# A bidirectional LSTM encoder and decoder: one order of work for both halves of the encoder, and a forget gate in PSUM

**Profiler page.** One profiled execution on the slowest core, in us unless ns is written; L12 is line 12 of the kernel. 1 busy time (PEld: TensorE's weight loads), 2 busy tenths in 40 slices (PEclk: granted clock), 3 DMA queues, 4 the chain that ended last, 5 costly groups with the idle time before them and its releaser, 6 DMA issues.

```text
span 1806.3 us, 78360 instructions
## 1 busy us (share of the span) xinstructions
PE 1549.5 (86%) x25216; PEld 1291.5 (72%) x25216; DVE 1444.7 (80%) x10012; ACT 1093.4 (61%) x8720; POOL 257.4 (14%) x337
## 2 busy tenths in 40 slices
PE   6999999999877777777767888888888888888887
PEld 5888888888666666666656777777777777777776
DVE  6999999999788888888876777777777777777776
ACT  5777777777666666666654455455554545545453
POOL 4222222222000000000001111111111111111111
PEclk7555555555555555555555555555555555555555
DMA  4111111111000000000000000000000000000000
GB/s 120 39 39 39 39 39 39 40 42 37 3 1 0 0 0 0 0 0 0 0 1 3 2 2 3 2 3 2 2 3 2 2 3 2 3 2 2 3 2 4
DMA packets 17737, 23.81 MB, mean 13 GB/s; under 512 B 12709, under 2 KB 12710, under 8 KB 17702
## 3 DMA queue, kind: packets, MB, share of 16 engines
q0 software_dynamic: 5120, 18.88, 3.7%
q1 hardware_dynamic: 12582, 4.50, 1.0%
HBM read 21.27 MB, written 2.10 MB: 13 GB/s over the span
## 4 chain that ended last, share of the span: by engine, by line
issue 30%; PE 29%; DVE 26%; POOL 8%; ACT 6%; DVEq 0%; DMA 0%; POOLq 0%; ACTq 0%
PE z_igo_f L570 11%; POOL ex L375 6%; PE z_f_f L570 5%; PE z_igo_b L570 5%; DVE gfcf L991 4%; ACT gff L391 4%; PE pB L570 4%; DVE pB L1000 3%; DVE pA L1000 3%; DVE hhif L1006 3%; PE pA L642 2%; POOL rstd L373 2%; DVE gfcb L991 2%; DVE csf L1000 1%; DVE csb L1000 1%
## 5 line engine op out<-in xcount | busy, mean ns | idle before, releaser
L570 PEld LDWEIGHTS z_igo_f<-hhif,hi 128*128 128x128 f16 x3072 | 222.4, 105 | 319.3 <-DVE hhif L1006 313.6
L570 PE MATMUL z_igo_f<-hhif,hi 128*128 128x16 f16 x3072 | 310.8, 182 | 140.4 <-DVE hhif L1006 129.6
L391 ACT ACTIVATE gff<-z_f_f 128x16 f32<-128x16 f32 x1024 | 187.5, 183 | 370.6 <-PE z_f_f L570 367.8
L570 PE MATMUL z_igo_f<-hhif,lo 128*128 128x16 f16 x3072 | 287.8, 174 | 0.0
L570 PE MATMUL z_igo_f<-hlof,hi 128*128 128x16 f16 x3072 | 233.0, 174 | 0.0
L570 PEld LDWEIGHTS z_igo_f<-hhif,lo 128*128 128x128 f16 x3072 | 230.8, 109 | 0.0
L991 DVE TENSOR_TENSOR gfcf<-gff,z_f_b 128x16 f32<-128x16 f32 x512 | 87.9, 172 | 153.7 <-ACT gff L391 147.2
L570 PE MATMUL z_f_f<-hlof,hi 128*128 128x16 f16 x1024 | 195.0, 190 | 0.0
L402 ACT ACTIVATE gof<-z_igo_f 128x16 f32<-128x16 f32 x1024 | 194.6, 190 | 0.0
L393 ACT ACTIVATE gif<-z_igo_f 128x16 f32<-128x16 f32 x1024 | 189.8, 185 | 0.0
L394 ACT ACTIVATE gfcf<-z_igo_f 128x16 f32<-128x16 f32 x1024 | 184.4, 180 | 0.0
(11 more groups left out here) (253 smaller groups left out, 6393.2 us busy)
## 6 DMA issues: line engine op xcount, KB each, us to landing
out_h<-yout SPq DMA_DIRECT2D x64, 32.0 KB
rows<-in_table,idx_c POOLq DMA_INDIRECT x58, 3.6
raw<-in_L_attn_Wd SPq DMA_DIRECT2D x2, 256.0 KB, 3.4
raw<-in_L_attn_Uf SPq DMA_DIRECT2D x1, 256.0 KB
raw<-in_L_attn_Ub SPq DMA_DIRECT2D x1, 256.0 KB
raw<-in_L_attn_Wf SPq DMA_DIRECT2D x2, 128.0 KB
raw<-in_L_attn_Wb SPq DMA_DIRECT2D x2, 128.0 KB
raw<-in_L_attn_Ud SPq DMA_DIRECT2D x1, 256.0 KB, 2.6
```

What stands on the lines that cost most here:

```text
L391: a.activation(gf[d][:], z_f[d][:, k * B:(k + 1) * B], ACT.Sigmoid, scale=1 / S).then_inc(af_, 1)
L570: return nc.tensor.matmul(o, l, r, start=start, stop=True, skip_group_check=True)
```

**Timings so far.**

| what | before |
| --- | --- |
| median of 3 runs (lowest, highest) | 1808.14 us (1807.84, 1809.61) |
| the profiled execution's own time | 1808.19 us |
| its span | 1806.3 us |
| busy in the span: TensorE, VectorE, ScalarE, GpSimd | 86%, 80%, 61%, 14% |
| first half of the encoder, 200 to 300 us: TensorE, VectorE, ScalarE busy | 98.35, 93.78, 77.10 us |
| second half, 700 to 800 us | 77.90, 81.75, 67.02 us |
| decoder, 1200 to 1400 us | 172.73, 149.10, 100.85 us |
| TensorE idle ahead of a step, second half (weight loads, at 701.39 us) | 0.58 us |
| first half, one f32 transpose; ScalarE copy of 256 columns; VectorE low part of 128 columns | 0.48; 0.40; 0.28 us |

**Reference program.**

```python
gathered = emb[clip(x[..., None] + offsets, 0, INP_SIZE - 1)]      # 16 x 512 x 9 x 64
h = einsum('btkh,ohk->bto', gathered, W) + b
xn = layernorm(h)
def step(carry, xw):                                               # 16 sequences, H = 128
    h, c = carry
    i, f, g, o = split(xw + h @ U, 4)
    c = sigmoid(f) * c + sigmoid(i) * tanh(g)
    h = sigmoid(o) * tanh(c)
    return (h, c), h
h_fwd, h_bwd = lstm(xn @ Wf + bf, Uf), lstm(xn @ Wb + bb, Ub, reverse=True)
dec = lstm(broadcast(concat([h_fwd, h_bwd])) @ Wd + bd, Ud, return_sequences=True)
h = h + dec @ Wo + bo
h = h + mixture_of_experts(layernorm(h))
```

**Change tried.** The first half takes the second half's order: both directions' gates on ScalarE and both recurrences on TensorE before the embedding's piece of that step, and on VectorE forget, cell, forget, cell, hidden, low, hidden, low, with embedding pieces at named places between. Its cells stay in SBUF. The last convolution block, of 64 rows, is padded with zeros to 128. In the encoder, the scan's two waits (for the forget product and for the input gates) become one wait on one counter. In the decoder, ScalarE writes the forget gate to PSUM, the forget product reads the old cell from SBUF, and one more copy a step, `keep`, brings the new cell there.

```diff
         def cell_bank(x):
-            return (x[:, 0:2 * B].rearrange("p (b k) -> p b k", k=2), x[:, 2 * B:3 * B], x[:, 3 * B:4 * B])
-        own = [(cs[d][:], tc[d][:], h32[d][:]) for d in range(2)]
-        late = [cell_bank(pA), cell_bank(pB)]
+            return (x[:, 0:2 * B].rearrange("p (b k) -> p b k", k=2), x[:, 2 * B:3 * B], x[:, 3 * B:4 * B], x[:, 4 * B:5 * B])
+        own = [(cs[d][:], tc[d][:], h32[d][:], gf[d][:]) for d in range(2)]
+        late = [cell_bank(x)[0:3] + (gf[d][:],) for d, x in enumerate((pA, pB))]
         decode = [cell_bank(z_f[1])]
...
-        def act_step(d, s, zi_, zf_, af_, ai_, ao_, n):
+        def act_step(d, s, home, zi_, zf_, af_, ai_, ao_, n):
             a = nc.scalar
             k = place(d, s)
             z = z_igo[d][s // SEED][:, k * 3 * B:(k + 1) * 3 * B]
             a.wait_ge(zf_, n)
-            a.activation(gf[d][:], z_f[d][:, k * B:(k + 1) * B], ACT.Sigmoid, scale=1 / S).then_inc(af_, 1)
+            a.activation(home[d][3], z_f[d][:, k * B:(k + 1) * B], ACT.Sigmoid, scale=1 / S).then_inc(af_, 1)
...
+            def embed(r, i, q, t, n, x):
+                c = i + SEED * q
+                if r == 0 and t:
+                    act.wait_ge(e_conv, c + SEED * 5)
                     act.wait_ge(e_xnT, c + SEED * 4)
-                    nc.scalar.activation(xT[:, bass.ds(col, P)], pB[:, P:P + P // 2].bitcast(F16), ACT.Copy).then_inc(e_xT, SEED)
+                    nc.scalar.activation(rT_hi[:, q, 0:2 * P], pA[:, 0:2 * P], ACT.Copy, scale=SX).then_inc(e_hi, SEED // 2)
+                if r == 1 and t:
+                    act.wait_ge(e_c1, c + SEED)
+                    nc.scalar.activation(rT_hi[:, q, 4 * P:5 * P], pB[:, 0:P], ACT.Copy, scale=SX).then_inc(e_hi4, SEED)
+                if r == 1 and x:
+                    col = i * (P // STEPS) + 3 * P if q else (NCH - 1) * P - i * (P // STEPS)
+                    if t:
+                        act.wait_ge(e_lo0, c + SEED)
+                    else:
+                        act.wait_ge(e_xnT, c + SEED * 4)
+                    nc.scalar.activation(xT[:, bass.ds(col, P)], pA[:, 2 * P:2 * P + P // 2].bitcast(F16), ACT.Copy).then_inc(e_xT, SEED)
+                if r == 2 and t:
+                    act.wait_ge(e_tr, c + SEED * 7)
+                    nc.scalar.activation(rT_hi[:, q, 2 * P:4 * P], pA[:, 2 * P:4 * P], ACT.Copy, scale=SX).then_inc(e_hi, SEED // 2)
+                if r == 3 and n:
+                    col = (NCH - 3) * D - i * (D // STEPS) if q else i * (D // STEPS) + 2 * D
+                    act.wait_ge(e_xn32, c + SEED * 5)
+                    nc.scalar.activation(xn[:, 0:D], xn32[:], ACT.Copy).then_inc(e_xnhi, SEED)
+                    nc.scalar.activation(h1[:].rearrange("p c d -> p (c d)")[:, bass.ds(col, D)], hx[:], ACT.Copy).then_inc(e_h1, SEED)
...
-            def pair(i, t, n, x, prep=False, last=False):
...
+            def pair(i, home, t, norm, x, prep=False):
                 for s in range(STEPS):
                     n = i + s + 1
-                    act_step(0, s, zi[0], zf[0], af[0], ai[0], ao[0], n)
-                    act_step(1, s, zi[1], zf[1], af[1], ai[1], None, n)
-                    act_cell(0, late, at[0], dc[0], n)
+                    q, r = divmod(s, SEED)
+                    act_step(0, s, home, zi[0], zf[0], af[0], dp[0], ao[0], n)
+                    act_step(1, s, home, zi[1], zf[1], af[1], dp[1], None, n)
+                    act_cell(0, home, at[0], dc[0], n)
                     act_out(1, s, ao[1])
-                    act_cell(1, late, at[1], dc[1], n)
+                    act_cell(1, home, at[1], dc[1], n)
+                    embed(r, i, q, t, norm[q], x[q])
+                    if prep:
+                        dec_hi(2 * s)
+                        dec_hi(2 * s + 1)
...
+            def product(q, part, dst):
+                for m, k in PRODUCTS[part]:
+                    last = mm(dst, (rT_hi, rT_hi, rT_lo)[k][:, q, m * P:(m + 1) * P], (cw_hi, cw_lo, cw_hi)[k][:, m, :],
+                              start=(m, k) == (0, 0))
+                return last
+            def embed(r, i, q, t, c, x):
                 j = i * 2 + q
-                later = not isinstance(j, int)
-                if h == 2 and (later or j > -5):
-                    pe.wait_ge(e_hx, SEED * (j + 5 if later else min(j + 5, NCH)))
-                if x and h == 2:
+                if r == 0 and t:
+                    pe.wait_ge(s_rows[q], i * 16 + 32)
+                    pe.wait_ge(e_split, SEED * (j + 6))
+                    for m in range(2):
+                        nc.tensor.transpose(pA[:, m * P:(m + 1) * P], rows[:, q, m * P:(m + 1) * P], ident[:])
+                if r == 0 and x:
+                    if c and not t:
+                        pe.wait_ge(e_split, SEED * (j + 6))
+                    pe.wait_ge(e_xT, SEED * (j + 3))
                     pe.wait_ge(e_xn, SEED * (j + 4))
...
+                    nc.tensor.transpose(pA[:, 2 * P:2 * P + P // 2].bitcast(F16), xn[:], ident16[:]).then_inc(e_xnT, SEED)
+                if r == 1 and c:
+                    pe.wait_ge(e_hx, SEED * (j + 5))
+                    if t:
+                        nc.tensor.transpose(pB[:, 0:P], rows[:, q, (NK - 1) * P:], ident[:]).then_inc(e_t4, SEED)
+                    product(1 - q, slice(0, 5), pB[:, 2 * P:2 * P + D]).then_inc(e_c1, SEED)
+                if r == 2 and t:
+                    pe.wait_ge(e_lo, SEED * (j + 1))
+                    for m in range(2, 4):
                         tr = nc.tensor.transpose(pA[:, m * P:(m + 1) * P], rows[:, q, m * P:(m + 1) * P], ident[:])
...
+                    tr.then_inc(e_tr, SEED)
+                if r == 3 and c:
+                    if t:
+                        pe.wait_ge(e_r4, SEED * (j + 7))
+                    product(1 - q, slice(5, len(PRODUCTS)), pB[:, 2 * P:2 * P + D]).then_inc(e_conv, SEED)
...
+                    half, r = divmod(s, SEED)
+                    cols = (i * P + (P + (half + 1) * SEED * B), (NCH - i) * P - half * SEED * B)
                     recur(0, UF, s, zi[0], zf[0], dhi[0], dlo[0], n)
                     recur(1, UB, s, zi[1], zf[1], dhi[1], dlo[1], n)
-                    for d, col in enumerate((i * P + (P + (half + 1) * SEED * B), (NCH - i) * P - half * SEED * B)):
-                        if r == 3:
-                            pe.wait_ge(af[d], n)
-                        seed_input(d, r, 1 - half, col)
+                    if s == SEED and x[0]:
+                        pe.wait_ge(e_xT, SEED * (i * 2 + 4))
+                    if r == SEED - 1:
+                        pe.wait_ge(af[0], n)
+                    seed_input(0, r, 1 - half, cols[0])
+                    if r < SEED - 1:
+                        seed_input(1, r, 1 - half, cols[1])
+                    embed(r, i, half, t, c[half], x[half])
+                    if r == SEED - 1:
+                        pe.wait_ge(af[1], n)
+                        seed_input(1, r, 1 - half, cols[1])
...
+            v.memset(convw[GK - (NK - 1) * P:P, NK - 1, :], 0.0).then_inc(s_pad, 1)
+            v.memset(rows[:, :, GK:], 0.0).then_inc(s_pad, 1)
...
+            def after_forget_f(r, i, q, t, n, x):
+                c = i + SEED * q
+                if r == 0 and n:
+                    dve.wait_ge(e_conv, c + SEED * 5)
+                    dve.wait_ge(e_h1, c + SEED * 4)
+                    v.scalar_tensor_tensor(out=hx[:], in0=pB[:, 2 * P:2 * P + D], scalar=1 / (SX * SW), in1=convb[:],
+                                           op0=ALU.mult, op1=ALU.add).then_inc(e_hx, SEED)
+                if r == 1 and n:
+                    dve.wait_ge(e_hx, c + SEED * 5)
                     v.bn_stats(st[:], hx[:]).then_inc(e_st, SEED)
-                if h == 2 and n:
-                    if not steps:
-                        dve.wait_ge(e_st, c)
+                if r == 2 and t:
+                    dve.wait_ge(e_hi4, c + SEED * 7)
+                    low_rows(q, slice(4 * P, 4 * P + D), pB[:, 0:D])
+                if r == 3 and n:
+                    dve.wait_ge(e_rstd, c + SEED * 5)
+                    v.tensor_scalar(xn32[:], hx[:], mv[:, 0:1], rstd[:], ALU.subtract, ALU.mult).then_inc(e_xn32, SEED)
+            def after_forget_b(r, i, q, t, n, x):
+                c = i + SEED * q
+                if r == 0 and x:
+                    dve.wait_ge(e_xnhi, c + SEED * 4)
+                    v.tensor_tensor(xn[:, D:2 * D], xn32[:], xn[:, 0:D], ALU.subtract).then_inc(e_xn, SEED)
+                if r == 1 and n:
+                    dve.wait_ge(e_st, c + SEED * 5)
                     v.bn_aggr(mv[:], st[:]).then_inc(e_mv, SEED)
...
+                if r == 2 and t:
+                    low_rows(q, slice(4 * P + D, 5 * P), pB[:, D:P], e_r4)
+                if r == 3 and t and q == 1:
+                    dve.wait_ge(e_hi, c + SEED * 7)
+                    low_rows(q, slice(3 * P, 3 * P + D), pA[:, 3 * P:3 * P + D])
```

(180 more changed lines are left out.)

159 lines of the change are left out of this document (19 added, 140 removed).

**Estimate beforehand.** The prediction took the latency of one recurrence step, 1024 times, as the bound. First half 10, second half 5 and decoder 8 summed to 23 us less, about 1785 us, range 1766 to 1806.

**Effect.** Change in run time: -0.41%.

The changed kernel takes 1800.93 us (median of 6 runs, 1800.30 to 1801.43) where the kernel before takes 1808.03 us in the same session (1807.70 to 1809.61). The ratio is 0.9959, with a 95% interval of 0.9947 to 0.9972: 7.1 us less.

A forecast was written before the change was run, and what follows sets the result against it.

The forecast's parts named there:

- what the embedding gives back in the new order: First half, 256 steps: VectorE's low part waits for ScalarE's copy ahead of the next forget product; 0.07 us a step given back.
- The base of that term: First half, 256 steps: a step was taken to last 1.77 us (201.79 less 200.02).
- The freed place ahead of the forget product: First half: forget product starts 0.31 us after its gate, 0.22 in the second half; freeing it gains at most 0.09 a step.
- The single scan wait: Encoder: one scan wait instead of two gains about 0.02 us a step; 5 us less in the second half's 256 steps.
- The gate into PSUM: Decoder, 512 steps: ScalarE's forget gate falls from 183 to 168 ns, 0.015 us a step, 8 us less.
- The added copy: Decoder: stands where VectorE waits for the hidden state's write, so hidden; in the slower case costs 0.03 us a step, 15 us.

**Why the prediction was wrong in size, and where it was right.**

The main cause of the measured outcome: the new order does speed up the recurrence in the encoder's first half, but it sets the embedding's pieces on VectorE into the recurrence's chain, and they take back about two thirds of it. Shown by a run with those pieces left out, and with them the waits of other engines for them: 1773.4 us where the changed kernel takes 1800.9, so together they cost 27.6 us. By steps of the first half with embedding (232 of them): the old order 1.852 us; the new order with no embedding 1.69; with the embedding's work on all engines but VectorE 1.733; with all of it 1.847. So 0.162 us a step was there to be had, and VectorE's pieces take back 0.114. The other 0.043 lie in the first, second and fifth of the eight steps that the loop runs in an iteration. About 0.02 of them is the first step's forget product, which starts 0.38 us after its gate in the loop and 0.22 in the same step outside it; the rest stands where ScalarE's copies are, and wasn't separated further. Only 2.35 us of the stage's 473 were gained.

Part of what is given back shows only inside the loop. One iteration of the same eight steps, with the same pieces, stands behind the loop as straight code. There a step of the changed kernel takes 1.787 us in the mean, where it takes 1.848 in the loop, and the first of the eight takes 1.75 instead of 2.06; the old order gains nothing there (1.859 against 1.851). So about 0.06 of the 0.157 us that the embedding gives back go with the loop. This is one iteration in the trace, and no run tested it.

The forecast was 23 us less, 1785 us; measured were 7.1 less. The direction was right and the range, 1766 to 1806, held the time; the sum was three times too large. By stages, the first half gained 2.35 us of the 10 that were forecast, the second half 1.6 of 5, the decoder 3.7 of 8; and 0.6 us were lost ahead of the first step, which the sum had left out and no run explains.

- **The step that failed: what the embedding gives back in the new order, put at 0.07 us a step, so that 0.04 stays.** The mechanism was named (ScalarE's copy waits for the transposes, VectorE's low part for the copy, and the low part stands ahead of the next forget product), but the give-back measured 0.157 (1.847 less 1.69), and this wait is only one of several. With the wait for the copy taken out of three pieces, 8.8 us went. Beside it, pieces stand between a forget product and its scan in the first, fourth, fifth and eighth step, and the scan comes 0.10 to 0.20 us later there; moving those behind the forward scan cost 20.8 us more, because the backward direction's chain comes next in VectorE's program. And the loop itself delays the first step, as said. In the old order the pieces stood right behind a scan, where VectorE has to wait for the tanh anyway: scan to hidden state is 0.50 us there with embedding and without.
- **The base of that term was also wrong.** The first half was taken to run at 1.77 us a step, from one step in the trace; its mean was 1.85, as each fourth step took 2.11 to 2.16, with seven convolution products on TensorE ahead of the recurrence. With 13 of 15 products left out the kernel before was 14.4 us faster. The new order splits them in 5 and 10 and hides them. This uncounted gain hid part of the uncounted loss: against a base of 1.775 the new order's 1.847 would have been a loss.
- **The freed place ahead of the forget product: right, though a little smaller.** At most 0.09 us a step was forecast, and 0.02 more for the single scan wait; together steps without embedding gained 0.085, from 1.775 to 1.69.
- **The single scan wait, 0.02 us a step, 5 us in the second half: right in seven of eight steps** (1.70 to 1.68), and lost in the remaining one: the first step of each loop iteration went from 1.71 to 1.83 us, since the forget product starts 0.39 us after its gate there, where it was 0.28 before the change. The stage gained 1.6 us. With sixteen steps in an iteration on all three engines, the step where the branch had been took 1.68 us and the kernel 2.7 us less, so the branch is what delays it. Why the branch costs more after the change than before wasn't tested.
- **The gate into PSUM: mechanism right, size off.** ScalarE's gate went from 183 to 168 ns as forecast, but the gain of 0.010 to 0.013 us reached only five of eight decoder steps: 3.7 us instead of 8. The added copy is hidden, as forecast: the low part still follows the hidden state by 0.21 us. In the other three, the third, fourth and eighth of eight, the forget product comes 0.016 us sooner after its gate too, but the step is no shorter; what sets them wasn't tried. The Trainium skill, "Perfetto Trace Analysis", section "Optimizing Scalar/DVE Operations", says that ScalarE has a smaller access overhead on PSUM than on SBUF; the trace agrees in direction, with these 15 ns.

**What to carry to other kernels.**

In this recurrence, a piece of side work was free only where its engine would wait anyway and where its own inputs were ready; ask of each place which instruction of the chain comes next on that engine, in program order and of either direction, and count the piece against that one. Take the length of a step as a mean over whole periods of the loop, not from one step. A gain per step holds only for the steps where that instruction is the last to be waited for; count them. Where some iterations of a loop also stand outside it, compare their steps: the difference is what the loop adds.

**What was not expected of the hardware.**

The loop branch shows in the chain: in the changed kernel's second half the first forget product of an iteration starts 0.39 us after its gate and the others 0.22, so one branch costs 0.17 us there. Before the change it was 0.06 (0.28 in the mean; 515.21 less 514.91 us is 0.30). The Trainium skill, "Advanced Engine Details and Errata", section "Control Flow Timing", gives about 108 ns for a compare-and-branch; the chain shows less than that before the change and more after it, and for this kernel the measurement decides.

Waits whose values hang on the loop's variable show in the chain as well. In the first step of an iteration in the first half, two register instructions of 0.04 us each (265.73 and 265.82 us) and a semaphore wait (265.90) stand in VectorE's program between the forget product at 265.70 and the embedding's piece at 265.97. In the same step behind the loop there is only the semaphore wait (442.90), and the piece comes 0.11 us after the product (443.00 less 442.89) instead of 0.27.
